# A three-sublayer decoder block: three early loads in place of four, and two re-ordered rows of transposes

### What does this kernel compute?

```python
# attention 1: latents of keys and values, 16 heads of 16, causal
K = (X @ WKc.T) @ WKu.T;  V = (X @ WVc.T) @ WVu.T;  Q = X @ WQ.T + bQ
out = softmax(mask(Q_h K_h^T / 4)) V_h @ WO.T + bO
x = layernorm(x + out)
# attention 2: channels are the 128 rows, 256 positions, 16 heads of 8, masked, on ctx
x = layernorm(x + xattn(x, ctx, mask, Wq, bq, Wk, bk, Wv, bv))
# feed-forward: relu^2 MLP (256 -> 1024 -> 256) + (x @ expert) * (sum of top 2 logits)
ffn = layernorm(y) * gamma + beta
x = layernorm(x + ffn)
```

### What was edited?

The query weights and the kv up-projections stand behind the input in the one tensor `front`, with kv behind the first query half; the four early loads become three, and the wait on `kv_in` goes. The transposes of unit 3 are split: its first two heads are turned ahead of `sums1(0)`, the other two behind it, so ScalarE counts `e1_ready` once more, in the middle of unit 3. `turn_att1(1)` stands ahead of `project1(0)`, without its wait for the first copy.

```diff
+K_UP = Q_LATE
+Q_LATE += DIM
 Q_ALL = Q_LATE + KC * P
+FRONT = 2 * KC * P
...
-        kv_sb = sb("kv_sb", [P, DIM])
+        kv_sb = wq_sb[:, K_UP:K_UP + DIM]
...
-            sp.dma_start(front_sb[:, :, :, :].rearrange("p a c k -> p (a c k)"), front).then_inc(front_in, 16)
-            sp.dma_start(wq_sb[:, 0:Q_LATE], wq[:, 0:Q_LATE]).then_inc(wq_first, 16)
-            sp.dma_start(kv_sb[:, :], kv_up).then_inc(kv_in, 16)
-            sp.dma_start(wq_sb[:, Q_LATE:Q_ALL], wq[:, Q_LATE:Q_ALL]).then_inc(wq_last, 16)
+            sp.dma_start(front_sb[:, :, :, :].rearrange("p a c k -> p (a c k)"), front[:, 0:FRONT]).then_inc(front_in, 16)
+            sp.dma_start(wq_sb[:, 0:Q_LATE], front[:, FRONT:FRONT + Q_LATE]).then_inc(wq_first, 16)
+            sp.dma_start(wq_sb[:, Q_LATE:Q_ALL], front[:, FRONT + Q_LATE:FRONT + Q_ALL]).then_inc(wq_last, 16)
             sp.wait_ge(wq_last, 16)
...
-            def turn1(u):
-                pe.wait_ge(e1_ready, u + 1)
+            def turn1(u, j0=0, j1=UNIT):
+                pe.wait_ge(e1_ready, u + 1 if j0 == 0 else u + 2)
...
-                for j in range(UNIT):
+                for j in range(j0, j1):
...
             def turn_att1(c):
                 pe.wait_ge(att1_ready, c + 1)
-                if c > 0:
-                    pe.wait_ge(att1_t_ready, c)
...
-            pe.wait_ge(kv_in, 16)
             pe.wait_ge(lat_ready, 1)
...
             turn1(2)
+            turn1(3, 0, UNIT // 2)
             sums1(0)
-            turn1(3)
+            turn1(3, UNIT // 2, UNIT)
             sums1(1)
...
             turn_att1(0)
+            turn_att1(1)
             project1(0)
-            turn_att1(1)
             project1(1)
...
-                ins.then_inc(e1_ready, 1)
+                    if j == UNIT - 1 or u == UNITS - 1 and j == UNIT // 2 - 1:
+                        ins.then_inc(e1_ready, 1)
...
-            act.wait_ge(e1_t_mm, UNITS)
+            act.wait_ge(e1_t_mm, UNITS + 1)
```

More of the change, by code:

```diff
@@ L95, in head_columns, with build @@
     return (np.arange(P)[:, None] // HEAD1 == np.arange(TILE1)[None, :]).astype(np.float32)
-def build(nc, front, wq, kv_up, row, cross, out_proj, expert, up, down, out):
+def build(nc, front, row, cross, out_proj, expert, up, down, out):
     es = ExitStack()
@@ L212, in build @@
         UP = [T[0][:, 0:DIM], T[0][:, BANK:BANK + DIM], T[1][:, 0:DIM], T[1][:, BANK:BANK + DIM]]
-        front_in, wq_first, wq_last, kv_in = sem("front_in"), sem("wq_first"), sem("wq_last"), sem("kv_in")
+        front_in, wq_first, wq_last = sem("front_in"), sem("wq_first"), sem("wq_last")
         row_in, cross_in, op_in = sem("row_in"), sem("cross_in"), sem("op_in")
@@ L900, in chunks, with early_weights @@
     return w.reshape(-1, P, w.shape[1]).transpose(1, 0, 2).reshape(P, -1)
-def query_halves(w, bias):
+def early_weights(w, bias, up):
     w = chunks(w.T).reshape(P, KC, KC, P)
-    return np.concatenate([w[:, :, 0, :].reshape(P, -1), bias.reshape(KC, P).T, head_columns(), w[:, :, 1, :].reshape(P, -1)], axis=1)
+    return np.concatenate([w[:, :, 0, :].reshape(P, -1), bias.reshape(KC, P).T, head_columns(), up, w[:, :, 1, :].reshape(P, -1)], axis=1)
 def strip_rows(bias, pen, top=0.0):
@@ L922, in laid_out @@
     latents = np.concatenate([a["L0_attn_WKc_w"].T, a["L0_attn_WVc_w"].T], axis=1)
+    early = early_weights(a["L0_attn_WQ_w"], a["L0_attn_WQ_b"], np.concatenate([a["L0_attn_WKu_w"].T, a["L0_attn_WVu_w"].T], axis=0))
     shared = dict(
-        wq=query_halves(a["L0_attn_WQ_w"], a["L0_attn_WQ_b"]),
-        kv_up=np.concatenate([a["L0_attn_WKu_w"].T, a["L0_attn_WVu_w"].T], axis=0),
         expert=chunks(np.concatenate([a["L0_ffn_expert_weight"], a["L0_ffn_gate_w"]], axis=1)).reshape(P, KC, -1),
@@ L932, in laid_out @@
         own.append(dict(
-            front=np.concatenate([chunks(a["x"][b].T), chunks(latents)], axis=1),
+            front=np.concatenate([chunks(a["x"][b].T), chunks(latents), early], axis=1),
             row=np.concatenate([mask[b], a["L0_attn_WO_b"], a["L0_xattn_bv"], a["L0_ffn_ln_gamma"], a["L0_ffn_ln_beta"]])[None, :],
```

### Where does the old version spend its time?

One profiled execution on the slowest core, in us unless ns is written; L12 is line 12 of the kernel. 1 busy time (PEld: TensorE's weight loads), 2 busy tenths in 40 slices (PEclk: granted clock), 3 DMA queues, 4 the chain that ended last, 5 costly groups with the idle time before them and its releaser, 6 DMA issues.

```text
span 58.7 us, 1242 instructions; the slowest of 8 cores (57.8 to 58.8 us)
## 1 busy us (share of the span) xinstructions
PE 50.4 (86%) x472; PEld 39.5 (67%) x472; DVE 31.2 (53%) x77; ACT 25.2 (43%) x60; POOL 16.7 (28%) x42
## 2 busy tenths in 40 slices
PE   4999999989977999999999999999999999970000
PEld 4968899965635978649566665554999999960000
DVE  0000738597540952999998952025235765328630
ACT  4401155994517890000770789798211553002200
POOL 4789439708800088873000000000000050000000
PEclk9999999999999999999999999999999999999996
DMA  0591299898999500000000000000000000000002
GB/s 0 196 196 59 39 247 308 209 256 262 295 317 359 212 17 0 0 0 0 17 0 0 0 6 0 11 0 0 0 0 0 0 11 0 0 0 0 0 0 89
DMA packets 1590, 4.56 MB, mean 78 GB/s; under 512 B 176, under 2 KB 688, under 8 KB 1328
## 3 DMA queue, kind: packets, MB, share of 16 engines
q1 hardware_dynamic: 1584, 4.48, 26.2%
HBM read 4.34 MB, written 0.13 MB: 76 GB/s over the span
## 4 chain that ended last, share of the span: by engine, by line
PE 75%; DVE 11%; ACT 7%; issue 1%; DVEq 0%
PE T L641 6%; PE T L444 6%; PE T L358 5%; ACT e L668 5%; DVE nmax L791 4%; PE D L444 4%; PE T L485 3%; PE D L485 3%; PE T L453 3%; PE V L655 3%; PE T L620 3%; PE D L655 3%; PE T L423 2%; PE D L375 2%; PE T L576 2%; PE D L453 2%
## 5 line engine op out<-in xcount | busy, mean ns | idle before, releaser
L453 PE MATMUL T<-q_row,k_row 32*128 32x256 f32 x32 | 6.6, 397 | 0.0
L444 PE MATMUL T<-k_row,q 32*128 32x256 f32 x36 | 6.5, 394 | 0.0
L350 POOL TENSOR_TENSOR x_beta<-x,row_sb 128x256 f32<-128x256 f32 x1 | 0.8, 750 | 20.2 <-DVE x L760 20.2
L791 DVE TENSOR_REDUCE nmax<-T 128x2 f32<-128x512 f32 x9 | 5.8, 682 | 0.0
L681 ACT ACTIVATE p<-T 128x512 f32<-128x512 f32 x7 | 4.2, 596 | 2.8 <-PE D L453 2.0
L765 DVE SCALAR_TENSOR_TENSOR q<-V,wq_sb 128x256 f32<-128x256 f32 (+1 forms) x3 | 1.5, 567 | 6.2 <-PE V L524 6.2
L358 PE MATMUL T<-const-bfloat16-1.0 128*128 128x128 bf16 x43 | 4.1, 262 | 0.8 <-PEq L947 0.8
L444 PE MATMUL D<-k_row,q 32*128 32x256 f32 x20 | 4.5, 397 | 0.1
L444 PEld LDWEIGHTS T<-k_row,q 32*128 32x128 f32 x36 | 4.1, 184 | 0.6 <-issue 0.5
L358 PEld LDWEIGHTS T<-const-bfloat16-1.0 128*128 128x128 bf16 x43 | 3.6, 120 | 1.3 <-issue 1.1
L453 PEld LDWEIGHTS T<-q_row,k_row 32*128 32x128 f32 x32 | 4.1, 184 | 0.4 <-DVE q_row L797 0.4
(11 more groups left out here) (164 smaller groups left out, 126.1 us busy)
## 6 DMA issues: line engine op xcount, KB each, us to landing
up_sb<-in_up SPq DMA_DIRECT2D x1, 1024.0 KB, 9.9
down_sb<-in_down SPq DMA_DIRECT2D x1, 1024.0 KB, 13.6
row_sb<-in_row SPq DMA_DIRECT2D x1, 576.0 KB, 6.2
op_sb<-in_out_proj SPq DMA_DIRECT2D x1, 384.0 KB, 4.4
cross_sb<-in_cross SPq DMA_DIRECT2D x1, 326.0 KB, 2.9
expert_sb<-in_expert SPq DMA_DIRECT2D x1, 264.0 KB, 10.8
front_sb<-in_front SPq DMA_DIRECT2D x1, 256.0 KB, 2.7
wq_sb<-in_wq SPq DMA_DIRECT2D x1, 133.0 KB, 2.7
```

Of the source, the lines that this page charges most:

```text
L444: mm = nc.tensor.matmul(S2_HOME[n][0][:, c * DIM:(c + 1) * DIM], q2[rows, g // 2, c * P:(c + 1) * P], k2_row[rows, g, :], start=True, stop ...
L453: mm = nc.tensor.matmul(T2_HOME[n][0][:, c * DIM:(c + 1) * DIM], k2_row[rows, g, c * P:(c + 1) * P], q2_row[rows, g, :], start=True, stop= ...
L791: nc.vector.reduce_max(nmax2[:, g, :, STRIP * j + MAX_AT + g % 2], S2_HOME[n][0].rearrange("p (c s) -> p c s", c=KC), axis=AX.X, negate=Tr ...
```

### How long did it take before?

| what | before |
|---|---|
| device time, median of 3 | 61.08 us (60.79 to 61.28) |
| the profiled execution's own time / its span | 61.01 us / 58.8 us |
| span and granted clock, die 0 (median) | 57.9 us, 0.983 |
| span and granted clock, die 1 (median) | 58.7 us, 0.992 |
| busy: TensorE / VectorE / ScalarE / GpSimd | 86% / 53% / 43% / 28% |
| issue of the loads: front, wq first, kv, wq last, cross | 0.79, 1.21, 1.68, 2.15, 6.10 us |
| TensorE, first query half: start, length | 5.05 us, 1.06 us |
| TensorE, kv up-projections: start | 6.04 us |
| VectorE, second attended half: start, length | 16.45 us, 0.29 us |

### What was expected?

The prediction took one self-attention chain of turn, copy and product in the first 19 us to set the end. Its terms, 0.74 + 0.25 - 0.2 = 0.8 us less, gave 60.3 us, range 59.7 to 61.0 us.

### What happened to the run time?

New time over old: 0.9885, so faster.

| | before | changed |
|---|---|---|
| device time, median of 9 | 60.99 us (60.77 to 61.28) | 60.32 us (60.05 to 64.16) |
| ratio, 95% interval | | 0.9885 [0.9853, 0.9917] |
| profiled execution: its own time / its span | 61.01 / 58.8 us | 60.43 / 58.2 us |
| span of the dies (median) | 57.9 / 58.7 us | 57.4 / 57.6 us |
| granted clock of the dies (median) | 0.983 / 0.992 | 0.982 / 0.977 |

The change makes the kernel 1.2% faster, 0.7 us.

A forecast was written before the change was run, and what follows sets the result against it.

The forecast's parts named there:

- The attended halves, 0.74 us: Last self-attention projection: with both turns in a row, the second product starts near 17.5 us, not 18.23; gain 0.74 us.
- Unit 3's first half turned earlier, 0.25 us: Unit 3's transposes: VectorE's 0.33 us idle ahead of its copy should go, with the waits behind it; gain 0.25 us.
- The joined load, a loss of 0.2 us with a landing between 4.5 and 5.5 us: Early loads: first query half, joined with kv, lands after its need at about 5.0 us; loss 0 to 0.5 us.
- slower case of 61.8 us: Early loads: joined load lands as late as kv or later, first scores and granted clock later, turns hidden: 61.8 us.
- The late first query half: Early loads: first query half landed at 3.8 us; joined with kv it lands at 4.5 to 5.5 us, likely costing 0.2 us.
- The later loads are not waited for: Loads behind the early ones: issued up to 0.47 us earlier, but nothing waits for them, so no term in the sum.
- the sum of 0.8 us: Whole kernel: 0.74 us from the attended halves plus 0.25 us from unit 3 less 0.2 us for the joined load.

### Why the prediction came out right, and which steps of it missed

The main cause of the gain is the order of the two attended halves. With that reordering alone the kernel took 60.21 against 60.94 us (ratio 0.9881 [0.9851, 0.9912]), the same as the whole change (60.32 against 60.99 us, 0.9885 [0.9853, 0.9917]). With everything but that reordering it took 61.05 us (1.0023 [0.9995, 1.0051]); there a late load held TensorE on seven of the eight cores as well, so the cleaner price is that of the first run.

- *The attended halves, 0.74 us: right, in mechanism and size.* The second turn used to stand in TensorE's program behind the first product, so turn, copy and product ran one after the other. Now the second turn runs while ScalarE copies the first half, the second copy runs under the first product, and the four matmuls follow each other. From the first reciprocal to the statistics it went from 3.19 to 2.46 us, 0.73 us less. It reached the end in full, since all the tail waits on this projection: the piece from the statistics to the end took 39.7 us in the mean of the eight cores, before and after. The Trainium skill, Perfetto Trace Analysis, "Optimization Strategies", advises that where the matmul engine idles for another engine, the engine that blocks the critical path is the one to work on; here the trace had 0.7 us of such idle time, and ScalarE, the engine waited for, needed no work: its copies take 0.28 us each in both kernels, and it was TensorE's own order that caused the wait.
- *Unit 3's first half turned earlier, 0.25 us: this step missed.* The prediction priced this step from VectorE's 0.33 us of idle time ahead of its copy, with the waits behind it. The copy did come 0.41 us earlier, but the stage's end came 0.07 us earlier only, and with this part alone the kernel took 61.01 against 60.94 us (1.0022 [0.9994, 1.0050]). The stage is bound by TensorE, which had 0.02 us of idle time in it; what was turned earlier pushed the first sums back, and the other half of unit 3 left TensorE at the same time as before. The chain of waits showed the back-to-back work ahead of the change; the idle time of an engine that was not the bottleneck was read in its place.
- *The joined load, a loss of 0.2 us with a landing between 4.5 and 5.5 us: right in size, its mechanism seen on one core only.* It landed at 4.7 us in the mean of the eight cores (issue at 1.21 us, 3.5 us to landing), and at 4.1 to 5.3 us on the single cores, so nowhere as late as 5.8 us, the landing of the kv weights from which the prediction counted its slower case of 61.8 us. With the loads alone the ratio was 1.0021 [0.9996, 1.0046], which is 0.13 us with an interval that reaches from nothing to 0.3 us. The late first query half, which the prediction named, shows on core 2 alone, where its weight loads waited 0.64 us. What TensorE waited for on the slowest core was the input ahead of it, 3.4 us to landing there in place of 2.6 us. That this comes from the joining is not shown: in the kernel with the loads alone the input took 2.9 us in the mean of the cores, before 2.8 us. The saved issue was worth nothing to the slowest core, because there the kv weights had landed by 5.8 us and were used at 6.04 us; only on core 3, an early one, had TensorE's matmuls waited for them, 0.38 us. The Trainium skill, DMA: Bandwidth & Descriptors, "Rules for kernel authors", says that the fixed cost of a transfer overlaps when it is issued early and waited for late; by that rule, the trace agrees on the slowest core, where the kv load's 4.1 us were over before its first use. The same page of the Trainium skill, "Anatomy of one DMA", gives about 2.0 us plus the bytes at 436 GB/s for transfers issued by GpSimd. These are issued by the sync engine; put through that formula all the same, the two sizes would take an estimated 2.3 and 2.6 us. Measured were 2.6 us (133 KB) and 3.9 us (261 KB) on the slowest core, with the neighbouring loads in flight, and the measurement decides.
- *"The later loads are not waited for": wrong on some cores.* The load of the broadcast rows feeds the sum that opens the projection. On core 1 of the changed kernel TensorE waited for it until 15.20 us, and it was 16.38 us before the first product began, 1.60 us behind the first reciprocal in place of 1.29 us. It did not set the slowest core of the changed kernel, but it limits what a faster start can bring: in the kernel with all but the reordering it held seven of eight cores. It needs no joined loads: with the transposes of unit 3 split and the four old loads it held two cores, by 0.2 and 0.4 us. And such a wait can be long. In the traced execution of the kernel with the loads alone the rows reached one core at 15.8 us only; TensorE was busy for 1.2 us of the three from 15 to 18 us, then its granted clock was 0.50 (1.2 GHz, the lower level) until 21.4 us, and this core's span was 60.9 us where the others had 57.8 to 58.8 us. That is one core of one execution; whether the joined loads make it more frequent is not shown.

So the sum of 0.8 us stood close to the measured 0.7 us partly by luck: the terms were 0.74, 0.25 and -0.2 us, the runs gave 0.73, not to be told from nothing, and about -0.1 us. The gain of unit 3 that did not come was in part made up by a loss smaller than the one taken off. Added up, the parts measured alone (0.73 us less, and twice about 0.13 us more) make 0.5 us less, where the whole is 0.7 us less. Each of the intervals reaches about 0.2 us to either side, so this can be chance; no run settles it.

### What carries over to other kernels?

Two independent chains of turn, copy, product that are issued one after the other on the same engine leave that engine waiting for each copy; put both turns ahead of both products, and the copy of the second runs under the first product. Before pricing an earlier copy by the idle time of the copying engine, look at the chain of waits: where the matmul engine runs back to back, reordering its work there won nothing here that can be told (0.07 us of the stage, ratio 1.0022). Joining loads that were already in flight together, and had already landed when the slowest core used them, won nothing here either. And before a difference in the first microseconds of one core is put down to an edit, compare the length of the same matmuls on other cores: here 0.61 and 1.06 us, by the clock that was granted.

### What did the runs show of the hardware?

The later loads started earlier and landed later. Eight kernels were traced, four with the four early loads and four with the three. With three, the row load was issued at 6.6 us (mean over the cores of four kernels) in place of 6.9 us, but landed at 14.2 us in place of 13.6 us:

| loads of the kernel | issued, mean us | landed, mean us of each of four kernels |
|---|---|---|
| four | 6.9 | 13.3, 13.7, 13.8, 13.8 |
| three | 6.6 | 14.0, 14.2, 14.2, 14.5 |

One 14.2 of these, that of the kernel with the loads alone, holds the core which got its rows at 15.8 us; without that core it is 13.9 us. The 1 MB load behind it followed the same way, 17.1 to 17.5 us with four and 17.8 to 18.6 us with three. What in the joined layout causes it (the longer rows in memory, or the later loads crowding the end of the early ones) was not tried.

The start of a core goes with the clock that TensorE is granted in the first 7 us. In the kernel before, the full clock is granted from 4.0 to 5.2 us on the cores of die 0 and from 6.2 to 6.8 us on those of die 1, and their first exps stand at 8.68 to 8.85 us and at 9.37 to 9.65 us.
